# Chunked retention: who turns the keys of two of eight steps, and in what order the work stands

**Profile.** How to read it: one execution, slowest core, us unless ns; L and a number is a source line. 1 busy time by engine, 2 the same in 40 slices (tenths; PEclk the granted TensorE clock), 3 DMA queues, 4 the chain that set the end, 5 groups by cost and what they waited for, 6 DMA issues and landing times.

```text
span 1161.3 us, 20523 instructions
## 1 busy us (share of the span) xinstructions
PE 1080.0 (93%) x6258; PEld 943.8 (81%) x6258; DVE 653.9 (56%) x1212; ACT 680.0 (59%) x1465; POOL 632.2 (54%) x626
## 2 busy tenths in 40 slices
PE   9999989998999989999899998989899998999968
PEld 8987869786897868978798877978789786997868
DVE  6765554555555555655545655455555546455546
ACT  9667555665566555665555746566556656566521
POOL 6548463663536636475544846366364754548434
PEclk9999999999999999999999999999999999999989
DMA  8123122231113221131222312223121322113232
GB/s 300 56 62 103 41 60 56 64 97 32 51 50 93 70 63 55 34 88 54 68 54 56 82 44 56 55 65 94 41 81 32 87 59 64 53 44 99 65 83 89
DMA packets 150690, 81.28 MB, mean 70 GB/s; under 512 B 108896, under 2 KB 130656, under 8 KB 150624
## 3 DMA queue, kind: packets, MB, share of 16 engines
q1 hardware_dynamic: 150336, 80.04, 25.1%
q10 hardware_dynamic: 288, 0.52, 0.1%
HBM read 65.32 MB, written 15.20 MB: 69 GB/s over the span
## 4 chain that ended last, share of the span: by engine, by line
PE 69%; DMA 7%; ACT 7%; DVE 6%; issue 5%; SPq 4%; POOL 0%; ACTq 0%; DVEq 0%; POOLq 0%
PE bank_q L1910 7%; PE bank_q L1911 6%; PE bank_q L1912 6%; PE outp L1910 4%; PE outp L1911 4%; PE outp L1912 4%; PE bank_p L1910 4%; PE bank_p L1911 4%; PE bank_p L1912 4%; PE bank_r L1910 4%; PE bank_r L1912 4%; PE bank_r L1911 4%; DMA raw<-w_chunks 3%; DMA keys_dram<-k_blocks 3%; PE att L2010 2%
## 5 line engine op out<-in xcount | busy, mean ns | idle before, releaser
L462 POOL TENSOR_TENSOR w_lo<-combo,w_hi 128x768 fp32r<-128x768 f32 (+1 forms) x128 | 164.4, 1292 | 135.4 <-ACT w_hi L658 135.4
L462 POOL TENSOR_TENSOR w_lo<-raw,w_hi 128x256 fp32r<-128x256 f32 (+1 forms) x128 | 131.7, 1032 | 122.6 <-ACT w_hi L658 122.1
L513 POOL TENSOR_TENSOR sum_sq<-sum_sq,square 128x512 f32<-128x512 f32 x64 | 82.4, 1287 | 110.4 <-ACT square L828 110.4
L1910 PE MATMUL bank_q<-c_hi,w_hi 128*128 128x512 f32 x276 | 112.9, 409 | 8.6 <-ACT xs L658 8.5
L1910 PE MATMUL outp<-wo_hi,g_hi 128*128 128x512 f32 x250 | 99.2, 397 | 19.5 <-DVE g_lo L1420 11.6
L1474 DVE TENSOR_TENSOR acc<-acc,outp 128x512 f32<-128x512 f32 x116 | 79.2, 683 | 65.5 <-PE outp L1912 65.1
L1911 PE MATMUL bank_q<-c_lo,w_hi 128*128 128x512 f32 x276 | 110.4, 400 | 0.0
L1912 PE MATMUL bank_q<-c_hi,w_lo 128*128 128x512 f32 x276 | 109.4, 396 | 0.0
L1911 PE MATMUL outp<-wo_lo,g_hi 128*128 128x512 f32 x250 | 98.2, 393 | 0.0
L1912 PE MATMUL outp<-wo_hi,g_lo 128*128 128x512 f32 x250 | 97.9, 391 | 0.0
L658 ACT ACTIVATE w_hi<-raw 128x256 fp32r<-128x256 f32 (+1 forms) x128 | 66.0, 523 | 47.7 <-DMA raw<-w_chunks 40.8
(11 more groups left out here) (318 smaller groups left out, 3497.1 us busy)
## 6 DMA issues: line engine op xcount, KB each, us to landing
raw<-w_chunks SPq DMA_DIRECT2D x165, 256.0 KB, 3.4
keys_dram<-k_blocks SPq DMA_DIRECT2D x256, 32.0 KB, 1.6
keys_t<-keys_dram SPq DMA_DIRECT2D x128, 64.0 KB, 2.4
near_dram<-near SPq DMA_DIRECT2D x2, 2048.0 KB, 10.0
table<-near_dram SPq DMA_DIRECT2D x32, 128.0 KB, 2.0
fade<-near_dram SPq DMA_DIRECT2D x32, 128.0 KB, 3.2
y<-x SPq DMA_DIRECT2D x8, 256.0 KB, 3.3
out<-acc SPq DMA_DIRECT2D x7, 256.0 KB, 2.2
```

The lines of the kernel that those rows point to most:

```text
L462: pool.tensor_tensor(piece(w_lo[i % 2], j), piece_source(i, j), piece(w_hi[i % 2], j).bitcast(F32), ALU.subtract).then_inc(wlo[j], 1)
L513: pool.tensor_tensor(sum_sq[:, s % 2, :], sum_sq[:, s % 2, :], square[:], ALU.add).then_inc(summed, 1)
L1910: pe.matmul(out_, a_hi, b_hi, start=start, stop=False, skip_group_check=True)
```

**Old kernel.**

| | before |
|---|---|
| time, median of 2 runs | 1161.47 us (1159.74 to 1163.19) |
| the profiled execution's own time | 1163.12 us |
| its span | 1161.3 us |
| PE busy | 1080.0 us, 93% |
| ACT busy | 680.0 us, 59% |
| DVE busy | 653.9 us, 56% |
| POOL busy | 632.2 us, 54% |
| mean granted TensorE clock | 0.981 of full speed |
| `keys_dram<-k_blocks` | 256 transfers of 32 KB, median 1.6 us from issue to landing |
| `keys_t<-keys_dram` | 128 transfers of 64 KB, median 2.4 us |
| `raw<-w_chunks` | 165 transfers of 256 KB, median 3.4 us |

**Reference program.**

```python
b, s, h, d, bs = 2, 512, 32, 128, 32                  # batch, tokens, heads, head size, block
x = hidden_states; xn = layernorm(x)
qkv = silu(xn @ qkv_w.T)                              # q, k, v: (b, s, h, d) each, all float32
def step(kv, blk):                                    # over blocks of 32 tokens
    cq, ck, cv = blk
    scores = einsum('bhnd,bhmd->bhnm', cq, ck) * diag_decay
    intra = einsum('bhnm,bhmd->bhnd', scores, cv)
    inter = einsum('bhnd,bhde->bhne', cq * q_decay, kv)
    return kv * block_decay + einsum('bhnd,bhne->bhde', ck * k_decay, cv), intra + inter
attn = scan(step, 0, blocks)                          # then RMS norm over all heads, norm_w
x = x + (sigmoid(xn @ gate_w.T) * normed) @ out_w.T + ffn(xn)   # ffn: base matrix + 8 LoRA experts, top 2
```

**Modification.** Two of the eight steps of a group, 2 and 6, are taken off the way through DRAM: TensorE transposes their keys into `side` just ahead of their scores, and ScalarE scales them from there into `keys_t`. The other six go as before, with a semaphore pair of their own each. `k_blocks` and `cross` become one buffer, so that VectorE waits for a key block's store before it writes `cross`. `ident` stays alive for the whole kernel. Several places in the orders of ScalarE and TensorE move; those of the loop are shown, and those of the last group are the same but where said.

```diff
+MOVED = (0, 1, 3, 4, 5, 7)
+TURNED = (2, 6)
...
-        cross = sb("cross", [P, HALF])
+        cross = k_blocks = sb("cross", [P, HALF])
+        ident = sb("ident", [P, P])
...
             def move_keys(g, s):
 
-                sp.wait_ge(k_turned, STEPS * g + s + 1)
+                sp.wait_ge(blocks_turned, STEPS * g + s + 1)
                 for i in range(D // 32):
-                    sp.dma_start(keys_dram[s % 2, :, i, :].rearrange("(j t) n -> t j n", j=4),
-                                 k_blocks[32 * i:32 * i + 32, :].rearrange("t (j n) -> t j n", j=4)).then_inc(keys_out, 16)
-                sp.wait_ge(keys_out, 64 * (STEPS * g + s + 1))
+                    sp.dma_start(keys_dram[MOVED.index(s) % 2, :, i, :].rearrange("(j t) n -> t j n", j=4),
+                                 k_blocks[32 * i:32 * i + 32, :].rearrange("t (j n) -> t j n", j=4)).then_inc(keys_out[s], 16)
+                sp.wait_ge(keys_out[s], 64 * g + 64)
                 at_least(sp, state_made, STEPS * g + s)
                 for a in range(2):
-                    sp.dma_start(keys_t[:, a, :].rearrange("p (i c) -> p i c", c=32), keys_dram[s % 2, :, :, 32 * a:32 * a + 32]).then_inc(keys_in, 16)
+                    sp.dma_start(keys_t[:, a, :].rearrange("p (i c) -> p i c", c=32), keys_dram[MOVED.index(s) % 2, :, :, 32 * a:32 * a + 32]).then_inc(keys_in[s], 16)
...
                 load_rows(0, 20 * g + 8, 20 * g + 9)
-                move_keys(g, 2)
                 load_fade(4 * g + 1)
                 unit_taken(g, QK2)
                 load_rows(1, 20 * g + 13, 20 * g + 17)
                 move_keys(g, 3)
...
                 load_fade(4 * g + 3)
-                move_keys(g, 6)
+                if final:
+                    load_y(0, 0)
                 move_keys(g, 7)
...
                     elif ROW[c] == 1:
                         at_least(act, scored, before(i, b))
-                        at_least(act, k_turned, before(i, b))
+                        s = 2 * (HEAD_OF[i] - 1) + b
+                        if s in MOVED:
+                            act.wait_ge(blocks_turned, STEPS * g + s + 1)
                         to, of = k_all[b][:], banks[c]
...
                 def keys(s):
 
                     N, h = STEPS * g + s, s // 2
-                    act.wait_ge(keys_in, 32 * (N + 1))
                     act.wait_ge(fades_now, g + 1)
-                    copy(keys_t[:, 0, :], keys_t[:, 0, :], scale=k_fade_now[:, 0, h:h + 1])
-                    copy(keys_t[:, 1, :], keys_t[:, 1, :], scale=k_fade_now[:, 1, h:h + 1]).then_inc(k_faded, 1)
+                    if s in MOVED:
+                        act.wait_ge(keys_in[s], 32 * g + 32)
+                        of = keys_t
+                    else:
+                        act.wait_ge(k_turned, turned_by_pe(g, s) + 1)
+                        at_least(act, state_made, N)
+                        of = side[:, 0:HALF].rearrange("p (t d) -> p t d", t=2)
+                    copy(keys_t[:, 0, :], of[:, 0, :], scale=k_fade_now[:, 0, h:h + 1])
+                    copy(keys_t[:, 1, :], of[:, 1, :], scale=k_fade_now[:, 1, h:h + 1]).then_inc(k_faded, 1)
...
                 weight(G23, 4)
-                keys(3)
                 squares(2)
...
                 probs(3)
+                keys(3)
                 weight(QK3, 1)
...
                 probs(5)
+                keys(5)
                 squares(4)
-                keys(5)
                 silu(QK3, "x")
...
                 hi(QK0, "p")
-                keys(7)
                 squares(6)
                 silu(QK0, "q")
                 gated_hi(6)
+                keys(7)
                 hi(QK0, "q")
                 probs(7)
...
                 def turn_keys(s):
-                    N, b = STEPS * g + s, s % 2
+                    b = s % 2
...
-                    at_least(dve, keys_out, 64 * N)
+                    last = MOVED[MOVED.index(s) - 1]
+                    if s:
+                        dve.wait_ge(keys_out[last], 64 * g + 64)
+                    else:
+                        at_least(dve, keys_out[last], 64 * g)
                     dve.transpose(k_blocks[:, :].rearrange("p (j a c) -> p j a c", a=2, c=32),
-                                  k_all[b][:, 0:HALF].rearrange("p (a j c) -> p j a c", a=2, c=32)).then_inc(k_turned, 1)
+                                  k_all[b][:, 0:HALF].rearrange("p (a j c) -> p j a c", a=2, c=32)).then_inc(blocks_turned, 2 if s - 1 in TURNED else 1)
...
                     dve.wait_ge(fade_in, 16 * (4 * g + s // 2) + 16)
+                    dve.wait_ge(keys_out[(1, 1, 3, 4, 5, 5, 7, 7)[s]], 64 * g + 64)
                     dve.tensor_tensor(cross[:], side[:, 0:HALF], fade[:], ALU.mult).then_inc(cross_made, 1)
...
                 lo(QK1, "p")
-                turn_keys(2)
                 lo(QK1, "q")
...
                 lo(QK3, "x")
-                turn_keys(6)
                 lo(QK3, "q")
...
                     if with_state:
                         state(s)
+                    if s in TURNED:
+                        at_least(pe, cross_made, N)
+                        for t in range(2):
+                            mm = pe.transpose(side[:, t * P:t * P + P], k_all[b][:, t * P:t * P + P], ident[:])
+                        mm.then_inc(k_turned, 1)
                     for a in range(2):
...
                 scores(2)
                 prod(QK2, 6)
                 output(-1)
-                prod(QK2, 2)
                 state(2)
-                prod(QK2, 5, 7)
+                prod(QK2, 2, 5)
+                prod(QK2, 7)
                 inter(2)
                 attend(2)
                 prod(QK2, 4)
-                scores(3, with_state=True)
+                scores(3)
                 prod(QK2, 3)
-                prod(G23, 1, 6)
+                prod(G23, 1)
+                state(3)
+                prod(G23, 6)
                 output(0)
...
                 output(7)
                 prod(QK0, 2)
-                prod(QK0, 5)
                 state(6)
-                prod(QK0, 7)
-                prod(QK0, 4)
+                prod(QK0, 5, 7)
                 inter(6)
                 attend(6)
+                prod(QK0, 4)
                 scores(7)
                 prod(QK0, 3)
-                output(8)
                 state(7)
                 prod(G01, 1)
+                output(8)
                 inter(7)
```

More of the change, by code:

```diff
@@ L66, in unit, with turned_by_pe @@
     return UNITS * g + i
+def turned_by_pe(g, s):
+    return len(TURNED) * g + TURNED.index(s)
 def ev(g, i):
@@ L128, in build @@
         fade = sb("fade", [P, HALF])
-        k_blocks = sb("k_blocks", [P, HALF])
         keys_t = sb("keys_t", [P, 2, D])
@@ L163, in build @@
             norm = sb("norm", [P, HEADS], at=before)
-            ident = sb("ident", [P, P], at=before)
         with ExitStack() as within:
@@ L242, in build @@
             sem(n) for n in ("scored", "odd_masked", "masked", "phi_done", "plo_done"))
-        k_turned, keys_out, keys_in, k_faded, fades_now, state_made, shi_done, slo_done = (
-            sem(n) for n in ("k_turned", "keys_out", "keys_in", "k_faded", "fades_now", "state_made", "shi_done", "slo_done"))
+        k_turned, blocks_turned, k_faded, fades_now, state_made, shi_done, slo_done = (
+            sem(n) for n in ("k_turned", "blocks_turned", "k_faded", "fades_now", "state_made", "shi_done", "slo_done"))
+        keys_out, keys_in = ({s: sem(f"{n}{s}") for s in MOVED} for n in ("keys_out", "keys_in"))
         cross_ready, cross_made, att_whole = sem("cross_ready"), sem("cross_made"), sem("att_whole")
@@ L299, in move_keys, with load_y @@
             def move_keys(g, s):
-                sp.wait_ge(k_turned, STEPS * g + s + 1)
+                sp.wait_ge(blocks_turned, STEPS * g + s + 1)
                 for i in range(D // 32):
-                    sp.dma_start(keys_dram[s % 2, :, i, :].rearrange("(j t) n -> t j n", j=4),
-                                 k_blocks[32 * i:32 * i + 32, :].rearrange("t (j n) -> t j n", j=4)).then_inc(keys_out, 16)
-                sp.wait_ge(keys_out, 64 * (STEPS * g + s + 1))
+                    sp.dma_start(keys_dram[MOVED.index(s) % 2, :, i, :].rearrange("(j t) n -> t j n", j=4),
+                                 k_blocks[32 * i:32 * i + 32, :].rearrange("t (j n) -> t j n", j=4)).then_inc(keys_out[s], 16)
+                sp.wait_ge(keys_out[s], 64 * g + 64)
                 at_least(sp, state_made, STEPS * g + s)
                 for a in range(2):
-                    sp.dma_start(keys_t[:, a, :].rearrange("p (i c) -> p i c", c=32), keys_dram[s % 2, :, :, 32 * a:32 * a + 32]).then_inc(keys_in, 16)
+                    sp.dma_start(keys_t[:, a, :].rearrange("p (i c) -> p i c", c=32), keys_dram[MOVED.index(s) % 2, :, :, 32 * a:32 * a + 32]).then_inc(keys_in[s], 16)
+            def load_y(u, b):
+                sp.wait_ge(scored if u == 0 else cross_ready, STEPS * SGS - 1 + b)
+                if b == 1:
```

(9 more changed lines are left out.)

**Outcome.** Change in run time: -4.4%.

The changed kernel takes 1110.45 us (median of 2 runs, 1107.44 to 1113.47) against 1161.47 us; the ratio is 0.9561, 95% interval 0.9434 to 0.9688. Five more runs beside nine of the kernel before gave 1113.15 against 1167.07 us, ratio 0.9540 (0.9526 to 0.9554): 54 us less.

The account below looks back on a forecast made before the run. TensorE, busy 93% of the span, was taken to bound the kernel. Gains less the transposes summed to 6.6 us a group, 53 us in eight; 60% of that, 32 us, was counted, giving 1129 us, range 1106 to 1151 us.

Parts of the forecast that it names:

- The discount: Over the whole sum: some gain returns as other waits, so only 60% of 53 us, 32 us, is counted.
- step 5's wait of 1.1 us: TensorE's wait in step 5 of each group: 1.1 us, forecast to stay.
- The wait for xs: TensorE's wait for xs, 1.3 us a group: perhaps half of it goes, counted as 0.6 us.
- The transposes: Four 128x128 float32 transposes a group on TensorE: about 0.22 us each, a cost of 0.9 us.
- Step 2's wait: TensorE's 2.8 us wait at step 2: weight load about 2.6 us earlier, 1.9 us goes, about 1 us stays.
- The slow matmuls behind it: Behind step 2's gap, matmuls took 0.43 us instead of 0.23 at a lower clock: up to 1.7 us back.
- Step 6's wait of 1.6 us: TensorE's wait at step 6 of each group: all 1.6 us goes.
- The 1.7 us that output(8) waited for g_lo: TensorE's wait at output(8): 1.7 us goes with output(8) put behind a state and a product.
- The way to the other side: VectorE's cross writes await key stores: four places a group, about 2 us each, about 1190 us; slower by over 2%: 0.06.

**Why the prediction was right, and which terms were mis-sized.**

The change made the kernel 4.6% faster, 1113 us against 1167 us on one chip (1110 against 1161 us in the first pair), because SyncE issues all loads in one order and waits in it, and the key transfers of two steps stood badly in that order. Ahead of step 2's state a weight load was stuck behind that step's key transfers, and ScalarE, also bound to its order, sat 5.1 us at it with the keys' scaling behind. Moving that one load ahead of the key transfers (and of the fade load behind them) in the kernel before, with no transpose by TensorE and nothing else changed, gave 35 us by itself (1133 against 1168 us). At step 6 the key stores were stuck behind a fade load and went out 3.4 us after their data was ready: with step 6 left on the way through DRAM and its stores issued ahead of that load, the kernel took 1113.4 us, as much as with both steps on TensorE. With step 2 left on DRAM and the weight load ahead of its transfers it took 1105 us. So for each of the two steps TensorE's transposes are one way of clearing SyncE's order and not a gain in themselves, and the way through DRAM was not too long. Both steps on DRAM with both cures, in the new orders, was not run.

Point by point; "a group" is four heads, and the figures of a group are those of one group in the traces of the kernel before and of the changed kernel:

- The forecast was 1129 us in a range of 1106 to 1151, with 0.65 on faster by over 2%. The direction and the range held; the middle was 16 to 19 us too high.
- It summed the gains that it named to 6.6 us a group, 53 us in eight, and counted 60% of that, 32 us, since some would come back as other waits. The group became shorter by 6.59 us (136.45 to 129.86). That this meets the 6.6 us is a coincidence. The discount was right in size: new waits did come back, 19.7 us over the span (17.0 us of `inter` for the low part of the state, 1.6 us of the transposes for `cross`, 1.1 us of step 7's state for its keys) where it allowed for 21. They were waits for VectorE above all, as its reason, that ScalarE and VectorE gain little of their own, would have it. What was too small was the sum of the gains: 8.9 us a group from the terms that it names, less the transposes, and 0.7 us more of matmuls that started slowly behind waits now gone. Less the 3.0 us that came back in this group, that is the 6.6 us.
- The largest of the terms too small is step 5's wait of 1.1 us, which was to stay and was put at nothing. It went, while with TensorE's and ScalarE's old orders put back it was there again at 1.14 us; so the new orders removed it, which put that step's scaling ahead of another operation of ScalarE. In its place `inter` of that step waits 0.84 us. The wait for xs went in full, 1.3 us and not 0.6. The transposes cost 0.44 us a group and not 0.9: each takes 0.11 us, where the forecast used 0.22 from the state's float32 matmuls. With each issued twice the kernel took 1112.0 us, no more than with each issued once (1113.2 us).
- Three terms were right in mechanism and size. Step 2's wait was to fall by 1.9 us, with about 1 us left: it went from 2.82 to 0.77 us, and ScalarE's idle time at the weight load from 5.13 to 1.99 us. The slow matmuls behind it were to give back up to 1.7 us: the eight matmuls behind step 2's state took 3.50 us from start to start and take 1.93 us now, 1.6 us less, and the granted clock of the 4 us behind the state went from 0.57 to 1.00. Step 6's wait of 1.6 us was to go, and went.
- The 1.7 us that output(8) waited for g_lo (its operand) was to go by moving output(8) behind the state of step 7. It went, and came back as a wait of up to 1.8 us of `inter` of step 7, because VectorE makes the low part of that state behind the addition of output(8): with that low part made ahead of the addition the kernel takes 1099.5 us and this wait is gone. With output(8) put back where it was the kernel is 12 us faster than the changed one (1100.8 us) and the wait for g_lo is only 0.6 us; the attention of step 6, which the change also moves ahead of a product, had most likely removed the rest. This part of the change is a loss.
- In all, idle time of PE fell from 8.59 to 3.79 us a group, the transposes added 0.44, and the rest of the 6.59 us, 2.2 us, is faster matmuls: the 1.6 us behind step 2's state, and matmuls right behind waits, the first of which takes 0.33 or 0.34 us to the next start instead of 0.23.
- The new orders are not good by themselves. Alone, on the kernel before, they cost 17 us (1184.3 us), since a state put a product earlier waits a product longer (4.4 and 3.0 us where it was 2.8 and 1.6); with the new key route they add 5.5 us of gain (1120.2 us without them, ratio 0.9587 against 0.9540).
- The way to the other side, that VectorE would wait about 2 us for key stores before writing into the shared buffer and the time be 1190 us, did not come: the changed kernel's trace has no wait of VectorE for a key store. The mechanism exists, and in nearly that size, where step 2's keys still go through DRAM (1.7 us a group, in a kernel of 1105 us), and it leaves 0.6 us of step 2's wait there. It is kept off in the changed kernel because the two steps have no key stores. A version with two buffers was not tried.

Of the clock: behind the 2.8 us gap of the kernel before the granted clock fell to its lower level of 1.2 GHz and a product's matmuls took 0.43 us instead of 0.23; behind the gaps of the changed kernel's first trace, 1.8 us at most in the loop, it stayed at 2.4 GHz. The Trainium skill, page "TensorE: Matmul & The Clock Gate", section "What's actually happening", has a gate with just these two levels, set by how busy the engine has been, and the trace agrees on the levels and on the direction. A gap under 2 us was not always short enough, though: in a second trace of the changed kernel the granted clock fell to 0.57 behind one of 1.96 us.

**What to carry to other kernels.**

When an engine idles at a DMA, look in the issuing engine's own order first: compare when the load was issued with when its buffer came free. Here one load could have gone out about 9 us earlier (its buffer's last reader ended at 624.8 us, it was issued at 633.6 us), and moving that line was worth two thirds of what the whole change brought (35 of 54 us). After a reorder, take each moved line back alone: a move that cured a wait when it was thought of can cost more than it saves once its neighbour has moved too. And when gains are summed from rows, go through every wait of the group, also those that are said to stay: here one put at nothing was the largest miss, while the discount for waits that come back was about right (19.7 us against 21).

**What was not expected of the hardware.**

```profile
574.46 0.71 PE L1991 MATMUL side<-v,keys_t 128*128 128x128 f32 x4 [3.26 <-ACT keys_t L658]
574.93 0.48 PE L1910 MATMUL bank_r<-c_hi,w_hi 128*128 128x512 f32 x1
575.24 0.40 PE L1911 MATMUL bank_r<-c_lo,w_hi 128*128 128x512 f32 x1
...
588.84 0.39 PE L1910 MATMUL side<-q_hi,state_hi 128*128 128x256 f32 x1 [1.83 <-DVE state_lo L1387]
...
590.00:594.00 4.00, 4.00 (x14) 0.57 0.11 33
```

  What decides between the two was not tested.
